# Graph attention with residual and layer norm on eight cores: spreads, early flags, sum copies and block order rearranged

## What was changed

The last two spread targets' products of pass two move: `spread_target(2, 0)` goes behind the last chunk of features, the others follow between the small products for the maxima, and 12 zero products ahead of pass one are dropped. ScalarE's copies of the third target go behind its loop over the chunks, that of the fourth's first half behind the first cast; its flag of unit 3 moves from the loop behind the exponentials, and flags of units 4 and 5 move ahead of its second cast. ScalarE copies pass one's sums after the flags of unit 34 instead of 35. In pass two four units instead of five are in block order. VectorE gives one compare each of units 50, 52 and 53 to ScalarE, and packs unit 2 ahead of the first low parts. The closing groups of blocks stay as they are.

```diff
-    EDGE = [1, 5]
+    EDGE = [1, 4]
...
-    EARLY_SIGNS = ((3, 0), (5, 0), (7, 1), (9, 1), (11, 2), (13, 2), (15, 3))
+    EARLY_SIGNS = ((3, 0), (5, 0), (7, 1), (9, 1), (11, 2), (13, 2))
...
-    SUMS_AT = 3
+    SUMS_AT = 2
...
-    KEEP_WARM = 12
...
-        return PAIRS[:2] if k % 3 and k < ENDS_AT else PAIRS[:1]
+        return PAIRS[:2] if k % 3 and k < ENDS_AT - 4 else PAIRS[:1]
...
-                if c == CHUNKS - 2:
-                    pe.wait_ge(dbc_scalar, 2 * HP)
-                    spread_target(2, 0)
-
-            spread_target(2, 1)
+
+            pe.wait_ge(dbc_scalar, 2 * HP)
+            spread_target(2, 0)
             pe.wait_ge(consts_ready, 1)
             pe.wait_ge(mx_ready, 1)
             nc.tensor.transpose(ps[0:MAXIMA, 0, 0:P], mx[:, :], ident[:, :]).then_inc(mxT_ready, 1)
+            spread_target(2, 1)
+            pe.wait_ge(diag_ready, 1)
+            nc.tensor.matmul(ps[:, 1, 0:MAXIMA], ones[:, :], mx_diag[:, :], start=True, stop=True).then_inc(mxa_ready, 1)
             pe.wait_ge(h_copied, CHUNKS)
             spread_target(3, 0)
-            pe.wait_ge(diag_ready, 1)
-            nc.tensor.matmul(ps[:, 1, 0:MAXIMA], ones[:, :], mx_diag[:, :], start=True, stop=True).then_inc(mxa_ready, 1)
             spread_target(3, 1)
-            zero_products(KEEP_WARM, 0)
...
-                if c == CHUNKS - 1:
-                    copy_target(2, 0)
-                    copy_target(2, 1)
...
+            copy_target(2, 0)
+            copy_target(2, 1)
             act.wait_ge(shifted, 1)
...
             for u in range(FIRST_UNITS):
-                if u == 0:
-                    copy_target(3, 0)
                 act.wait_ge(first_f, u + 1)
...
                 if u == 0:
+                    copy_target(3, 0)
                     copy_target(3, 1)
...
-            for j, h in scalar_pairs(EARLY_SIGNED)[:2]:
-                sign(EARLY_SIGNED, j, h)
+            signs(EARLY_SIGNED - 1)
+            j, h = scalar_pairs(EARLY_SIGNED)[0]
+            sign(EARLY_SIGNED, j, h)
             high_parts(0)
-            for k in range(EARLY_SIGNED, TOTAL):
+            signs(EARLY_SIGNED, 1)
+            for j, h in scalar_pairs(EARLY_SIGNED + 1)[:2]:
+                sign(EARLY_SIGNED + 1, j, h)
+            high_parts(1)
+            signs(EARLY_SIGNED + 1, 2)
+            for k in range(EARLY_SIGNED + 2, TOTAL):
                 signs(k)
-                if k == EARLY_SIGNED:
-                    high_parts(1)
-                elif k % VU == HIGH_AT and k // VU + 1 < CAST_FROM:
+                if k % VU == HIGH_AT and k // VU + 1 < CAST_FROM:
...
             product(0)
+            pack_unit(2)
             low_parts(0)
-            pack_unit(2)
             product(1)
```

More of the change, by code:

```diff
@@ L279, in _ @@
         def _(pe):
-            def zero_products(n, bank):
-                for _ in range(n):
-                    nc.tensor.matmul(ps[:, bank, 0:P], zeros16[:, :], zeros16[:, :], start=True, stop=True)
             pe.wait_ge(zeros_ready, 1)
@@ L418, in _ @@
                         j, h = scalar_pairs(k)[turn % 2]
-                        closing = turn % 2 == len(scalar_pairs(k)) - 1
                         act.wait_ge(s_copied, 1)
@@ L422, in _ @@
                         last = sign(k, j, h)
-                        if closing:
+                        if turn % 2:
                             last.then_inc(signs_ready, 1)
                         turn += 1
+            copy_target(2, 0)
+            copy_target(2, 1)
             act.wait_ge(shifted, 1)
@@ L437, in high_parts, with signs @@
                                fbuf[:, n % NF, t0 * HP:QV, :, :].rearrange("p (t h) k v -> p t (h k v)", h=HP)).then_inc(hi_ready, 1)
-            def signs(k):
+            def signs(k, done=0):
                 if k >= NMASK:
                     act.wait_ge(units_done, k - NMASK + 1)
-                for j, h in scalar_pairs(k)[2 if k == EARLY_SIGNED else 0:]:
+                for j, h in scalar_pairs(k)[done:]:
                     last = sign(k, j, h)
```

## What the kernel has to compute

```python
h_prime = (x @ weight.T).reshape(n, heads, f_out)          # n 8192, 4 heads of 32
alpha_src = jnp.sum(h_prime * att_src, axis=-1)
alpha_dst = jnp.sum(h_prime * att_dst, axis=-1)
C = alpha_src[None, :, :] + alpha_dst[:, None, :]
adj_t = adj_matrix.T[..., None]
tau = adj_t * jnp.exp(jnp.maximum(0.2 * C, C))
att_weights = tau / jnp.sum(tau, axis=1, keepdims=True)
z = jnp.einsum('mnh,nhf->mhf', adj_t * att_weights, h_prime)
x = layernorm(x + z.reshape(n, heads * f_out) + bias)
```

## Baseline

| what | value |
|---|---|
| time, median of 3 runs | 236.08 us (236.04 to 236.75) |
| profiled execution | 235.65 us, span of its slowest core 233.9 us |
| busy TensorE / VectorE / ScalarE | 211.4 / 209.2 / 197.2 us |
| chain that ended last | VectorE 61%, TensorE 13%, issue 13%, ScalarE 9% |
| TensorE busy and granted clock, 36 to 64 us | 25.95 of 28.00, 1.00 |
| 64 to 112 us | 47.80 of 48.00, 1.00 |
| 112 to 132 us | 17.59 of 20.00, 1.00 |
| 132 to 206 us | 73.67 of 74.00, 1.00 |
| 206 to 222 us | 14.48 of 16.00, 0.89 |
| one spread (two products) in the chain, at 27.53 us | 1.05 us |

### One profiled run, no edit

How to read it: one execution, slowest core, us unless ns; L and a number is a source line. 1 busy time by engine, 2 the same in 40 slices (tenths; PEclk the granted TensorE clock), 3 DMA queues, 4 the chain that set the end, 5 groups by cost and what they waited for, 6 DMA issues and landing times.

```text
span 233.9 us, 7285 instructions; the slowest of 8 cores (231.5 to 233.9 us)
## 1 busy us (share of the span) xinstructions
PE 211.4 (90%) x3265; PEld 203.3 (87%) x3265; DVE 209.2 (89%) x292; ACT 197.2 (84%) x224; POOL 32.4 (14%) x66
## 2 busy tenths in 40 slices
PE   1999989999799999999997799999999999979930
PEld 1689849999699999999997799999999999969920
DVE  3559868989999999999999999999999999993683
ACT  2489777999999999989999999999999999951230
POOL 2105829200000000000000000101000001001450
PEclk9998899999999999999999999999999999997995
DMA  6999999999999999999923211202020202000011
GB/s 119 283 263 142 98 87 88 85 87 88 87 85 87 83 84 84 88 88 87 79 36 88 49 24 29 44 5 48 4 48 3 49 3 49 0 3 1 3 45 45
DMA packets 9663, 16.18 MB, mean 69 GB/s; under 512 B 1056, under 2 KB 3360, under 8 KB 9632
## 3 DMA queue, kind: packets, MB, share of 16 engines
q0 software_dynamic: 5616, 10.28, 48.4%
q1 hardware_dynamic: 3872, 5.31, 8.4%
q10 hardware_dynamic: 144, 0.13, 0.2%
HBM read 38.47 MB, written 0.52 MB: 167 GB/s over the span
## 4 chain that ended last, share of the span: by engine, by line
DVE 61%; PE 13%; issue 13%; ACT 9%; DMA 2%; POOL 1%; POOLq 0%; SPq 0%; DVEq 0%
DVE mask L551 21%; DVE mask L533 21%; DVE vals L640 7%; ACT mask L391 6%; DVE fbuf L648 6%; PE ps L307 5%; PE ps L357 3%; PE ps L292 3%; DMA x_all<-in_xT 2%; PE ps L353 2%; ACT vals L436 1%; ACT hp L408 1%; DVE hp L669 1%; POOL rstd L932 1%; DVE stats L804 0%
## 5 line engine op out<-in xcount | busy, mean ns | idle before, releaser
L357 PE MATMUL ps<-vals,mask 128*128 128x132 f16 x2048 | 182.0, 220 | 0.0
L391 ACT ACTIVATE mask<-d_bc,s_all 128x1024 fp8e4<-128x1024 f32 x157 | 165.3, 1145 | 0.0
L357 PEld LDWEIGHTS ps<-vals,mask 128*128 128x128 fp8e4 x2048 | 160.0, 97 | 0.0
L353 PE MATMUL ps<-vals,x_all 128*128 128x132 f16 x512 | 91.4, 223 | 2.0 <-DVE mask L551 2.0
L353 PE MATMUL ps<-vals,adj_low 128*128 128x132 f16 x512 | 89.8, 221 | 2.1 <-DVE mask L551 2.0
L533 DVE TENSOR_SCALAR mask<-d_bc,neg_s 128x1024 fp8e4<-128x1024 f32 x99 | 70.4, 742 | 0.5 <-ACT hp L408 0.5
L353 PEld LDWEIGHTS ps<-vals,x_all 128*128 128x128 fp8e4 x512 | 49.7, 97 | 3.1 <-DVE mask L551 2.6
L353 PEld LDWEIGHTS ps<-vals,adj_low 128*128 128x128 fp8e4 x512 | 49.2, 96 | 2.8 <-DVE mask L551 2.4
L551 DVE SCALAR_TENSOR_TENSOR mask<-mask,adj_low 128x1024 int32<-128x1024 int32 (+1 forms) x26 | 38.0, 1461 | 1.3 <-ACT mask L391 1.3
L551 DVE SCALAR_TENSOR_TENSOR mask<-mask,x_all 128x1024 int32<-128x1024 int32 (+1 forms) x26 | 37.8, 1459 | 0.0
L910 POOL DMA_DIRECT2D vals<-fbuf x7 | 5.2, 736 | 148.0 <-DVE fbuf L648 138.5
(11 more groups left out here) (87 smaller groups left out, 71.4 us busy)
## 6 DMA issues: line engine op xcount, KB each, us to landing
adj_low<-in_adj POOLq DMA_DIRECT2D x16, 256.0 KB, 23.1
x_all<-in_adj POOLq DMA_DIRECT2D x16, 256.0 KB, 59.0
x_all<-in_xT SPq DMA_DIRECT2D x6, 512.0 KB, 10.2
vals<-fbuf POOLq DMA_DIRECT2D x7, 264.0 KB, 3.3
x_all<-in_xT SPq DMA_DIRECT2D x4, 256.0 KB, 11.6
x_res<-in_x_own SPq DMA_DIRECT2D x1, 512.0 KB, 7.3
out<-y SPq DMA_DIRECT2D x3, 128.0 KB, 1.8
w_in<-in_weights ACTq DMA_DIRECT2D x1, 128.0 KB, 2.9
```

Source lines behind the costliest of these rows:

```text
L353: nc.tensor.matmul(ps[:, b, HP * 2 * PW:SETS * 2 * PW].rearrange("p (l h v) -> p l h v", l=2, h=HP), adj_unit(u)[:, j, m], v.rearrange("p ...
L357: last = nc.tensor.matmul(ps[:, b, h * 2 * PW:(h + 1) * 2 * PW].rearrange("p (l w) -> p l w", l=2), mask_of(k, j, h)[:, m], v[:, :, h * PW ...
L391: return nc.scalar.activation(mask_of(k, j, h), d_bc[:, i * HP + h, :], ACT.Sign, bias=s_all[:, at:at + 1], saturate=False)
```

## A guess before measuring

The handover from last mask through TensorE's blocks to VectorE's closing steps sets the end; a mask 0.6 later, shorter blocks and a shrunken 1.16 wait make 1.2 to 2 us: 234.2 us, range 232.3 to 235.7, faster 0.79.

## Measured

The edit cost 0.58% of the run time.

The changed kernel took 238.37 us, the median of 20 runs (235.03 to 239.46), against 236.12 for 20 runs of the kernel before. With disturbed executions left out of both (7 of the 20 after the change), the ratio is 1.0058, 95% interval 1.0032 to 1.0084: slower by 0.6%. The profiled execution took 237.65 us, its slowest core (core 0) a span of 235.9.

What follows compares the result with a forecast made beforehand.

Steps and rivals of the forecast that it cites:

- ScalarE gets 1.5 us back early, so the last mask comes 0.6 later: ScalarE's flags: three more cost 3.15 us, 1.5 is regained; last flag near 208.9, last mask near 210.1 against 209.48.
- The last features come 1.05 us sooner, because no spread stands in front: Front, ScalarE's 1.48 us wait for the last features: about 1.05 goes, as a spread no longer stands ahead.
- ScalarE's wait of 2.03 us for a product of VectorE is filled with flags: ScalarE at 41.48 us: flags fill the 2.03 wait, though later copies of targets eat part of the gain.
- TensorE's 2.4 us at the turn of the passes vanish but pay nothing: TensorE's 2.4 us wait for copies of pass one's sums mostly vanishes; it only reaches unready masks sooner, perhaps costing clock.
- The handover at the end gains 1.2 to 2 us, with four units in block order and the mask 0.6 later: Behind the last mask: blocks of 24 products instead of 30, VectorE's 1.16 wait shrinks or goes; 1.2 to 2 us gained.
- The base of the sum: End of the kernel before: VectorE needs 17.2 us from sums of blocks 0 and 1 to its last step (213.59 to 230.81).
- The slower side: ScalarE regains nothing early, last flag ends at 210.4, TensorE idles longer, first blocks at lower clock: 237.3 us; slower 0.07.

## Afterwards

### Why the prediction was wrong

The main cause of the slower time is the three compares that went from VectorE to ScalarE. ScalarE already ran without a gap from the turn of the passes to its last flag (72 flags from 132.30 to 207.28 us in the kernel before), and its flag costs 1.05 us where the compare costs 0.71 (70.4 us for 99). Given back alone, they took the changed kernel from 238.37 to 235.59 us, from a ratio to the kernel before of 1.0058 (1.0032 to 1.0084) to one of 0.9956 (0.9914 to 0.9998); added alone to the kernel before they made it 239.89 us, ratio 1.0146. The gain of the block order (four units instead of five taken block after block at the end) is real and was lost to them: with five again the changed kernel took 239.81 us, ratio 1.0159.

- "ScalarE gets 1.5 us back early, so the last mask comes 0.6 later": failed, and it is the step that turned the sign. The three flags cost 3.15 as predicted, but the last flag came 2.54 us later behind the last features (180.11 instead of 177.57), so the return was 0.6. ScalarE's waits behind the last features show the same: 2.69 us before, 2.06 after. The mask came 1.68 later instead of 0.6.
- "The last features come 1.05 us sooner, because no spread stands in front": failed, and it is what was missing in the return. TensorE did come to them sooner, and then waited 0.9 to 3.6 us on every core for the last load of x. The last copies of features began at 28.86 to 31.11 us before and at 29.28 to 31.62 after. ScalarE's 1.48 us wait was put down to TensorE by the profile, and I didn't ask what TensorE would wait for next. Nor did I look at the clock of that stretch: the features from which the spread's price was read ran at a granted clock of 0.81 to 0.84 from 20 to 28 us. The same front at 1.00, in the kernel before with the compares alone moved, waited 0.5 to 1.5 us for that load on six of eight cores, with the spread still ahead.
- "ScalarE's wait of 2.03 us for a product of VectorE is filled with flags": right in itself, its cast there waited no more. But most of it came back in another place: the later copies of targets waited 0.26 and 0.91 us for their spreads, and the first cast 0.89 us instead of 0.42.
- "TensorE's 2.4 us at the turn of the passes vanish but pay nothing": right. The wait fell to 0.3, and TensorE's waits for masks rose from 4.0 to 5.4 us.
- "The handover at the end gains 1.2 to 2 us, with four units in block order and the mask 0.6 later": right in its mechanism, too large in its sum. Its own terms (a wait of 1.16 us for blocks 2 and 3 that goes, a first block shorter by 0.35, a mask later by 0.6) add up to 0.9 us, or to 1.3 if the first block saves twice as much at half the clock. From mask to last step the gain was 1.38 us on a core at the full clock (19.72 to 18.34) and 1.41 on one at the lowered clock (21.33 to 19.92). Less the 1.68 of the mask, nothing is left: 0.30 us on the wrong side.
- The base of the sum was the slowest core, whose clock had fallen at the end (21.33 us from mask to last step; 19.72 on a core where it held). The prediction took its tail for the rule. That cost the gain little, as it was the same at either clock, but it hid that the clock differs from core to core, and the slowest core sets the time: in the changed kernel's profile core 5 lost 1.58 us in the tail (19.92 against 18.34 on core 2), and core 0 ran the spreads behind a late load at a granted clock of 0.57 (28 to 36 us) and lost 1.4 us there.
- The slower side was named in its right form: ScalarE gets little back, TensorE stands idle longer, 237.3 us. It was given too small a chance.

What stays open: why the slowest core is over a microsecond later in the median, when a core at the full clock lost only 0.30. In the two profiled executions the slowest cores' spans differ by 2.0 us (233.9 and 235.9). Of these, 1.92 had passed when the last copy of features began (29.70 and 31.62, behind a load that TensorE waited 3.6 us for), and 0.08 came after it, with a fallen clock on either core: at the end before, in the spreads after. Spans and mean granted clocks of all cores are on record for the 20 runs of the changed kernel: the 28 core spans of 160 with a mean clock of 0.970 or less have a median of 236.0 us, the 45 with 0.985 or more one of 232.3, and in 14 of the 20 runs the slowest core is one of the 28. With the compares given back, 3 core spans of 80 had so low a clock. So late cores and a lowered clock go together, and less often without the three flags; where in the kernel the clock fell in those runs isn't shown. The run that filled the last waits with zeros (237.39 us, ratio 1.0090) delayed the blocks by as much as it kept of the clock. That the spread's new place makes the front late was tried and not borne out: put back, the time was 239.30 us, ratio 1.0108.

### What to carry to other kernels

Two engines that both run without a gap to the end are both limits: before work moves from one to the other, work out when each would end, at its own price for that work, and move none if the receiver is the later one. Time that a producer "gets back" counts only if the next thing it waits for is there sooner, too; follow the wait one step further, to the load. Look at the granted clock of the stretch from which a saving is read, too: another execution may not have it. And compare a tail on a core whose clock held, not on the slowest.

### What the runs showed of the hardware

- The same wait can cost a clock level or not. The granted clock of the changed kernel from 206 to 224 us, on core 3 and on core 5 (us; busy us and instructions by engine; clock, DMA share, GB/s):

```profile
206.00:224.00 18.00, 14.30 (x249) 14.01 (x246) 11.63 (x34) 8.34 (x17) 5.31 (x11) 1.00 0.03 10
...
206.00:224.00 18.00, 15.70 (x245) 15.40 (x242) 10.53 (x30) 7.51 (x15) 4.39 (x10) 0.91 0.03 8
```

  TensorE waited for masks 5.4 us in all on either core, 2.1 at the longest; core 3 went on at 2.4 GHz and closed a block every 1.4 us, core 5 ran the first blocks at the 1.2 GHz level and took 2.3 and 2.1 for the first two. The Trainium skill, in "TensorE: Matmul & The Clock Gate", section "What's actually happening", states those two levels and that the slow one is the state of an idle engine; core 5 agrees, with 0.62 granted from 212 to 214 us and 0.52 from 214 to 216, right behind the wait that ended at 211.75, while core 3 kept the fast one behind a wait of the same length.
- A flag's time isn't all columns. The Trainium skill, in "ScalarE: Activation LUTs", section "Step-by-step: what each stage is for", states 0.833 ns an element whatever the function, once the pipe is full; as an estimate from that page that is 0.85 us for 1024 columns. The trace has 17 flags in 17.78 us, 1.05 each, so some 0.2 us of a flag is something else.
- Earlier features can run into the next stream: with the compares back on VectorE, core 4 had its features two us sooner than core 3, its VectorE waited 2.1 us for adjacency loads (0.5 on core 3), and its last mask ended 0.8 us later.
- One stage can have another clock in another execution: from 20 to 28 us, in the fp32 features, all eight cores had 0.81 to 0.84 in the profile of the kernel before and 1.00 in the six other profiles. A spread's two products took 1.23 us there on core 0 of the kernel before, and 1.02 on core 2 of the changed kernel at 1.00.
